# Two attention layers on eight cores: the passage from layer to layer re-dealt among the engines, with idle TensorE products while it waits

**Profiler page.** One profiled execution on the slowest core, in us unless ns is written; L12 is line 12 of the kernel. 1 busy time (PEld: TensorE's weight loads), 2 busy tenths in 40 slices (PEclk: granted clock), 3 DMA queues, 4 the chain that ended last, 5 costly groups with the idle time before them and its releaser, 6 DMA issues.

```text
span 506.4 us, 14386 instructions; the slowest of 8 cores (503.0 to 506.4 us)
## 1 busy us (share of the span) xinstructions
PE 460.5 (91%) x5272; PEld 276.2 (55%) x5272; DVE 329.2 (65%) x593; ACT 385.8 (76%) x721; POOL 303.4 (60%) x170
## 2 busy tenths in 40 slices
PE   3989998999999999899819999999989999999997
PEld 1354575557655566456404435765657556665563
DVE  2787694787678857736476677866764678473043
ACT  3957788888888897995628487887898889979730
POOL 7535577567765787774013565686567666878820
PEclk9999999999999999999957999999999999999999
DMA  7910140010000400200000100200000012000004
GB/s 180 296 25 1 30 140 3 9 35 3 2 1 22 128 2 1 66 2 3 1 0 1 42 1 23 65 2 1 23 23 1 3 23 64 1 4 1 3 22 145
DMA packets 10691, 17.74 MB, mean 35 GB/s; under 512 B 1408, under 2 KB 5504, under 8 KB 10624
## 3 DMA queue, kind: packets, MB, share of 16 engines
q1 hardware_dynamic: 10624, 16.83, 11.5%
HBM read 10.50 MB, written 2.10 MB: 25 GB/s over the span
## 4 chain that ended last, share of the span: by engine, by line
PE 70%; ACT 12%; issue 8%; DVE 5%; DMA 2%; POOL 2%; POOLq 0%; ACTq 0%; SPq 0%; DVEq 0%
PE g_bank L628 17%; PE s_bank L698 9%; PE s_bank L699 8%; PE m_bank L646 6%; PE o_bank L717 5%; PE o_bank L718 5%; PE o_bank L719 5%; ACT p_f L971 4%; ACT p_hi L972 4%; PE g_bank L653 3%; PE o_bank L646 2%; PE s_bank L653 2%; DVE maxes L1108 2%; PE g_bank L752 2%; POOL p_lo L538 2%
## 5 line engine op out<-in xcount | busy, mean ns | idle before, releaser
L538 POOL TENSOR_TENSOR p_lo<-p_f,p_hi 128x1024 f16<-128x1024 f32 x126 | 269.7, 2144 | 129.3 <-ACT p_hi L972 129.0
L971 ACT ACTIVATE p_f<-s_bank 128x512 f32<-128x512 f32 x256 | 154.5, 604 | 52.8 <-PE s_bank L699 49.4
L972 ACT ACTIVATE p_hi<-s_bank 128x512 f16<-128x512 f32 x256 | 154.5, 604 | 0.0
L1108 DVE TENSOR_REDUCE maxes<-m_bank 128x1 f32<-128x512 f32 x182 | 122.5, 686 | 35.9 <-PE m_bank L646 34.4
L698 PE MATMUL s_bank<-q_a,k_a 128*128 128x512 f16 x256 | 97.1, 379 | 12.4 <-ACT p_hi L972 7.9
L717 PE MATMUL o_bank<-v,p_hi 128*128 128x65 f16 x960 | 99.2, 194 | 1.9 <-DVE o_pair L1129 0.8
L718 PE MATMUL o_bank<-v,p_hi 128*128 128x64 f16 x960 | 99.4, 193 | 0.0
L719 PE MATMUL o_bank<-v,p_lo 128*128 128x65 f16 x960 | 99.0, 193 | 0.0
L699 PE MATMUL s_bank<-q_b,k_b 128*128 128x512 f16 x256 | 96.8, 378 | 0.0
L717 PEld LDWEIGHTS o_bank<-v,p_hi 128*128 128x128 f16 x960 | 88.5, 97 | 11.9 <-issue 4.5
L718 PEld LDWEIGHTS o_bank<-v,p_hi 128*128 128x128 f16 x960 | 88.0, 99 | 7.2
(11 more groups left out here) (216 smaller groups left out, 734.5 us busy)
## 6 DMA issues: line engine op xcount, KB each, us to landing
w_in<-w_qkv SPq DMA_DIRECT2D x5, 768.0 KB, 6.1
x_f<-x SPq DMA_DIRECT2D x8, 256.0 KB, 8.3
proj_in<-w_proj SPq DMA_DIRECT2D x4, 512.0 KB, 5.9
k_b<-k_a SPq DMA_DIRECT2D x16, 128.0 KB, 2.3
q_a<-q_a SPq DMA_DIRECT2D x16, 128.0 KB, 2.3
out<-y SPq DMA_DIRECT2D x8, 256.0 KB, 2.5
y<-w_qkv SPq DMA_DIRECT2D x2, 768.0 KB, 12.1
w_in<-w_qkv SPq DMA_DIRECT2D x4, 192.0 KB, 6.1
```

The source lines that it names most:

```text
L538: pool.tensor_tensor(p_lo[:, u % 2, mt:mt + 2, :], p_f32[:, j % RING, :].rearrange("p (t n) -> p t n", t=2), p_hi[:, u % 2, mt:mt + 2, :], ...
L971: act.activation(p_f32[:, j % RING, half_cols(T % 2)], s[:, :], ACT.Exp, scale=EXP_SCALE)
L972: act.activation(p_hi[:, u % 2, T % MT, :], s[:, :], ACT.Exp, scale=EXP_SCALE).then_inc(p_made, 1)
L1108: dve.tensor_reduce(maxes[:, h, mh, nt:nt + 1], m[:, :], AX.X, ALU.max).then_inc(max_read, 1)
```

**Starting point.**

- time before, median of 3: 507.44 us
- the profiled execution: time, and span of its slowest core (5): 507.96 us, 506.4 us
- span of the eight cores: 503.0 to 506.4 us
- TensorE (PE) busy: 460.5 us, 91%
- ScalarE (ACT) busy: 385.8 us, 76%
- VectorE (DVE) busy: 329.2 us, 65%
- GpSimd (POOL) busy: 303.4 us, 60%
- chain that ended last: PE 70%, ACT 12%, issue 8%, DVE 5%

**Computes.**

```python
def layer0(x, w_qkv, w_proj, gamma, beta):
    q, k, v = einsum('oc,bcn->bon', w_qkv, x).reshape(B, 3, 8, 64, N)   # q = [:, 0], ...
    a = softmax(einsum('bhdn,bhdm->bhnm', q, k) * 64 ** -0.5)
    out = einsum('bhnm,bhdm->bhdn', a, v).reshape(B, 512, N)
    out = einsum('oc,bcn->bon', w_proj, out)
    return group_norm(out, 8, gamma, beta, eps=1e-5) + x

def layer1(x, norm_w, norm_b, qkv_w, qkv_b, proj_w, proj_b):
    h = group_norm(x, 8, norm_w, norm_b, eps=1e-5)
    q, k, v = split(conv1x1(h, qkv_w, qkv_b), 3)
    a = softmax(einsum('bhci,bhcj->bhij', q, k) * 64 ** -0.5)
    h = einsum('bhij,bhcj->bhci', a, v)
    return x + conv1x1(h, proj_w, proj_b)
```

**Patch.** Five things are done.

- The reads of the last projected banks are dealt anew: ScalarE takes one square fewer than before, VectorE one more, in another order. `late_columns` of the right half no longer waits for all reads, and goes ahead of the left half; `late_means` takes each half when it is ready.
- `early_variance` and `factors` compute the same statistics by other terms: parts that need only early statistics are taken ahead, and the bias that only the residual of layer 1's output needs (`bias_of_x1`) is made behind the last tile.
- The tile (1, 0) and the right halves are made in float32 on ScalarE, the right halves now in the list of layer 1's opening copies: tiles 0 and 1 before copy 0, tiles 2 and 3 before copy 3. GpSimd keeps the low parts of the right halves.
- TensorE runs products whose results are not read (`keep_busy`, 256 columns each, float16): 18 before the first product of the kernel, 14 behind the first tile's products, 11 ahead of `late_means` and 22 behind it.
- ScalarE runs one tiny activation at the start, before the first weights have come.

```diff
-ACT_READS = (('y', 2, 0), ('square', 2, 0), ('y', 3, 0), ('square', 3, 0), ('turn', 1), ('y', 1, 0), ('square', 1, 0), ('y', 0, 1), ('square', 0, 1), ('y', 1, 1), ('square', 1, 1), ('y', 2, 1), ('square', 2, 1), ('y', 3, 1), ('y', 0, 0), ('square', 0, 0))
-DVE_READS = (('cross', 2, 0), ('cross', 3, 0), ('turn', 1), ('early',), ('cross', 1, 0), ('cross', 1, 1), ('cross', 0, 1), ('cross', 2, 1), ('cross', 3, 1), ('square', 3, 1), ('cross', 0, 0), ('columns', 0))
+ACT_READS = (("y", 2, 0), ("square", 2, 0), ("y", 3, 0), ("square", 3, 0), ("turn", 1), ("y", 1, 0), ("y", 0, 1),
+             ("y", 1, 1), ("y", 2, 1), ("square", 0, 1), ("y", 3, 1), ("square", 2, 1), ("square", 3, 1), ("y", 0, 0), ("square", 0, 0))
+DVE_READS = (("cross", 2, 0), ("cross", 3, 0), ("turn", 1), ("early",), ("cross", 1, 0), ("cross", 1, 1), ("cross", 0, 1),
+             ("square", 1, 0), ("cross", 3, 1), ("cross", 2, 1), ("square", 1, 1), ("columns", 1), ("cross", 0, 0),
+             ("columns", 0))
 CROSS_FIRST = ((1, 1), (3, 1))
 EARLY_SLOT = 28
+H_BY_ACT = ((1, 0), (0, 1), (1, 1), (2, 1), (3, 1))
+LOW_BY_POOL = ((0, 1), (1, 1), (2, 1), (3, 1))
+RIGHT_BEFORE_ACT = (0, 0, 3, 3)
+WARM_OPEN = (18, 14)
+WARM_NEXT = (11, 22)
...
-            return (x_low_pool, k + 1) if nh else (x_low, NH * CT + k + 1)
+            return (x_low_pool, X_LOW[k, nh]) if (k, nh) in LOW_BY_POOL else (x_low, NH * CT + X_LOW[k, nh])
+
+        def h_ready(k, nh):
+
+            return (h_made_act if (k, nh) in H_BY_ACT else h_made), H_MADE[k, nh]
...
+            pool.engine_nop().then_inc(means_filled, 1)
...
-            for k in range(CT):
-                x_rest(k)
-            pool.wait_ge(x_low_pool, CT)
+            for at in LOW_BY_POOL:
+                x_rest(*at)
+            pool.wait_ge(x_low_pool, len(LOW_BY_POOL))
             open_layer(1)
...
+                    if L == 0 and k == 0:
+                        keep_busy(m_bank[0], WARM_OPEN[1])
...
             def late_means():
 
-                pe.wait_ge(late_ready, 1)
                 means = o_bank[1][:, 5 * CT:11 * CT].rearrange("p (s c) -> p s c", c=CT)
-                for nh in range(NH):
-                    ins = pe.matmul(means, group_mean[:, :], late[:, nh, 1:7, :], start=(nh == 0), stop=(nh == NH - 1))
+                for n, nh in enumerate((1, 0)):
+                    pe.wait_ge(late_ready, n + 1)
+                    ins = pe.matmul(means, group_mean[:, :], late[:, nh, 1:7, :], start=(n == 0), stop=(n == 1))
                 ins.then_inc(late_made, 1)
 
+            def keep_busy(bank, count):
+
+                halves = group_mean[:, :].bitcast(F16)
+                for _ in range(count):
+                    pe.matmul(bank[:, 0:2 * P], halves[:, 0:P], halves[:, :], start=True, stop=True)
+
+            pe.wait_ge(means_filled, 1)
+            keep_busy(m_bank[0], WARM_OPEN[0])
             open_layer(0)
             attend(0)
             close(0)
+            pe.wait_ge(o_read, UNITS)
+            keep_busy(o_bank[0], WARM_NEXT[0])
             late_means()
+            keep_busy(o_bank[0], WARM_NEXT[1])
             open_layer(1)
             attend(1)
             close(1)
...
                 for n, (what, it, *h) in enumerate(open_acts[L]):
+                    for k in range(CT):
+                        if L and RIGHT_BEFORE_ACT[k] == n:
+                            x_round(k, 1)
+                            if (k, 1) in H_BY_ACT:
+                                normalise(k, 1)
...
+            act.wait_ge(const_step, 1)
+            act.activation(norm_a[0][:, 0:1], no_bias[:, :], ACT.Copy).then_inc(table_loaded, 1)
...
                 x_round(k, 0)
-            for k in range(CT):
-                x_round(k, 1)
-                normalise(k)
+                if (k, 0) in H_BY_ACT:
+                    normalise(k, 0)
             act.wait_ge(params_ready, 1)
...
+                sq, product, c0, rest, counts2, x_gain = (small_one(n) for n in (0, 1, 8, 9, 10, 11))
                 dve.wait_ge(early_made, 1)
                 need(link(dve.tensor_copy(em[:, :, :], o_bank[1][:, 0:5 * CT].rearrange("p (s c) -> p s c", c=CT))))
-                need(link(dve.tensor_tensor(small_one(0), em[:, 0, :], em[:, 0, :], ALU.mult)))
-                link(dve.scalar_tensor_tensor(out=small_one(8), in0=em[:, 2, :], scalar=EPS, in1=small_one(0),
-                                              op0=ALU.add, op1=ALU.subtract))
+                need(link(dve.tensor_tensor(sq, em[:, 0, :], em[:, 0, :], ALU.mult),
+                          dve.tensor_tensor(counts2, em[:, 1, :], em[:, 1, :], ALU.mult),
+                          dve.tensor_tensor(product, em[:, 0, :], em[:, 1, :], ALU.mult),
+                          dve.tensor_tensor(rest, offset[0][:, :], em[:, 0, :], ALU.subtract)))
+                link(dve.scalar_tensor_tensor(out=c0, in0=em[:, 2, :], scalar=EPS, in1=sq, op0=ALU.add, op1=ALU.subtract),
+                     dve.tensor_tensor(counts2, em[:, 4, :], counts2, ALU.subtract),
+                     dve.tensor_tensor(x_gain, em[:, 3, :], product, ALU.subtract))
...
             def late_columns(nh):
 
                 first = 0 if nh else 1
-                if nh == 0:
-                    dve.wait_ge(act_read, max(ACT_READ[what, ot, 0] for what in ("y", "square") for ot in range(CT)))
-                    dve.wait_ge(dve_read, max(DVE_READ["cross", ot, 0] for ot in range(CT)))
-                else:
-                    dve.wait_ge(act_read, len(ACT_READ))
-                    dve.wait_ge(dve_read, len(DVE_READ))
+                dve.wait_ge(act_read, max(n for it, n in ACT_READ.items() if it[2] == nh))
+                dve.wait_ge(dve_read, max(n for it, n in DVE_READ.items() if it[2] == nh))
                 link(dve.tensor_tensor(late[:, nh, 3:5, :], late[:, nh, 0:2, :], by_gain[:, first:first + 2, :], ALU.mult))
-                ins = dve.tensor_tensor(late[:, nh, 5:7, :], late[:, nh, 1:3, :], by_gain[:, 3:5, :], ALU.mult)
-                if nh:
-                    ins.then_inc(late_ready, 1)
-                else:
-                    link(ins)
+                dve.tensor_tensor(late[:, nh, 5:7, :], late[:, nh, 1:3, :], by_gain[:, 3:5, :], ALU.mult)\
+                    .then_inc(late_ready, 1)
...
-                x_mean, counts, _, x_gain, counts2 = (early_mean[:, n, :] for n in range(5))
-                sq, t1, t3, t4, u, w1, z, inverse, c0 = (small_one(n) for n in range(9))
+                x_mean, counts = early_mean[:, 0, :], early_mean[:, 1, :]
+                sq, p1p1, p1n, p1x, m1x, m1n, m1g, inverse, c0, rest, counts2, x_gain = (small_one(n) for n in range(12))
                 a, b = norm_a[0][:, :], norm_b[0][:, :]
                 dve.wait_ge(late_made, 1)
                 need(link(dve.tensor_copy(late_mean[:, :, :], means)))
                 first = link(dve.tensor_tensor(sq, m1, m1, ALU.mult))
-                second = link(dve.tensor_tensor(t1, m1, counts, ALU.mult), dve.tensor_tensor(t3, m1, x_gain, ALU.mult),
-                              dve.tensor_tensor(t4, m1, counts2, ALU.mult))
+                second = link(dve.tensor_tensor(p1p1, m_gain, m_gain, ALU.mult),
+                              dve.tensor_tensor(p1n, m_gain, counts, ALU.mult),
+                              dve.tensor_tensor(p1x, m_gain, x_mean, ALU.mult))
                 need(first)
                 dve.scalar_tensor_tensor(out=var[0][:, :], in0=s1, scalar=EPS, in1=sq, op0=ALU.add, op1=ALU.subtract)\
                     .then_inc(var_ready[0], 1)
+                third = link(dve.tensor_tensor(m1x, m1, x_gain, ALU.mult), dve.tensor_tensor(m1n, m1, counts, ALU.mult),
+                             dve.tensor_tensor(m1g, m1, gain[0][:, :], ALU.mult))
                 need(second)
-                third = link(dve.tensor_tensor(u, m_gain, t1, ALU.subtract), dve.tensor_tensor(w1, m_cross, t3, ALU.subtract),
-                             dve.scalar_tensor_tensor(out=z, in0=m_gain2, scalar=-2.0, in1=t4, op0=ALU.mult, op1=ALU.add))
+                fourth = link(dve.tensor_tensor(p1p1, m_square, p1p1, ALU.subtract),
+                              dve.tensor_tensor(p1n, p1n, m_gain2, ALU.subtract),
+                              dve.tensor_tensor(sq, sq, counts2, ALU.mult),
+                              dve.tensor_tensor(p1x, m_cross, p1x, ALU.subtract))
+                need(third)
                 dve.wait_ge(var_ready[0], 1)
-                link(dve.reciprocal(inverse, var[0][:, :]))
-                need(third)
-                fourth = link(dve.tensor_tensor(t4, z, m1, ALU.mult), dve.tensor_tensor(t1, u, u, ALU.mult),
-                              dve.tensor_tensor(t3, x_mean, u, ALU.mult))
+                link(dve.tensor_tensor(m1n, m_gain, m1n, ALU.subtract), dve.reciprocal(inverse, var[0][:, :]))
                 need(fourth)
-                fifth = link(dve.tensor_tensor(t4, m_square, t4, ALU.add), dve.tensor_tensor(w1, w1, t3, ALU.subtract))
```

(114 more changed lines are left out.)

**After the run.** The kernel now needs 0.97% less time.

The changed kernel took 502.24 us (502.05 to 502.36 us; the kernel before, beside it, 506.79 and 507.44 us). The ratio is 0.9903, with a 95% interval of 0.9874 to 0.9931: faster, by 1% and not by 2%. Executions that were some 20 us or more slower, with cores at a lower clock, are left out here and in all that follows. Run once more, beside the kernel before at 507.44 us, the same kernel took 503.43 us, ratio 0.9924 (0.9907 to 0.9941).

What follows compares the result with a forecast made beforehand. At the passage the prediction saw a serial chain, not TensorE, as the bound, then the half clock. 507.4 - 4.0 (passage) - 0.9 (opening) = 502.5 us, range 500.0 to 505.2 us.

Steps and rivals of the forecast that it cites:

- The chain: Passage from layer 0's last projection to layer 1's first product: shorter serial chain opens layer 1 some 2.3 us earlier.
- the reads dealt anew: Close of layer 0: ScalarE drops one read, right columns leave the tail; group means start about 1.3 us earlier.
- a warm clock and half of the means ahead: Group means in the passage: warm TensorE clock and half the means taken ahead give about 0.4 us.
- fewer dependent steps: From the means to the second variance and on to the norm bias: 0.6 us gained.
- The clock in layer 1's left products: Layer 1's left products: TensorE at full clock ends them at 271.4 us, not near 273.5 us; 2.0 us gained.
- VectorE's pace: Layer 1's left products: VectorE delivers the fourth left tile only at 270.13 us; full-clock TensorE would end 1.3 us later.
- a new limit: Right halves in layer 1 become the supply, ScalarE at 1.6 us a tile between its copies; 0.3 us taken back.
- The opening: Kernel opening: 4.6 us of products ran at half clock; loads and splits limit the gain, taken as 0.9 us.
- cost nothing: Idle TensorE products fill waits and should cost nothing; no time was charged for them.

Runs made afterwards that it cites:

- the gap filled: Changed kernel plus idle TensorE products between the halves of the group means and behind second variance, root and norm bias: 502.51 us, ratio 0.9909.

**Why the prediction was nearly right in time, and wrong in the clock.**

The main cause of the measured gain is the shorter serial chain between the last projection of layer 0 (TensorE's last product there) and the first product of layer 1, with TensorE waiting at its end: 14.02 us before and 11.28 us after, on the mean of the cores. That is 2.7 us of the 3.3 to 3.4 us by which the passage got shorter, the stretch from that last projection to the fourth maximum of layer 1. Another 0.6 us comes from ScalarE's order behind it. The forecast was 502.5 us; measured were 502.24 us, and 503.43 us when the kernel ran again.

- **The chain: right, and sized a little low.** The prediction took 1.3 us for the reads dealt anew, 0.4 us for a warm clock and half of the means ahead, 0.6 us for fewer dependent steps: 2.3 us. Measured: 2.03 us up to the copy of the late means and 0.70 us in the small steps. With the lists of reads as before and all else changed, 1.4 us of it came back (5.66 us instead of 4.27 us) and the kernel took 504.88 us, beside 507.06 us for the kernel before. The steps from copy to norm bias took 5.18 us before and 4.48 us in every kernel that has the new terms.
- **The clock in layer 1's left products: the step that failed.** The prediction was that TensorE, held warm by the idle products, would end the 24 products on the left halves 2.0 us earlier, bound by VectorE's fourth tile. Measured: 7.46 us before, 7.35 and 7.50 us after, nothing. The 22 idle products end long before the first real one. On three of the eight cores they took 2.56 us, TensorE then rested for 4.7 us, and the clock fell to 1.2 GHz in that rest. On the other five it had fallen already at 251 to 254 us, in or behind shorter rests of 0.73 and 1.11 us; the idle products took 3.9 to 4.2 us there, the clock came back, and it fell again around the first real product, behind a rest of 3.0 to 3.3 us. Either way 8 to 14 of the 24 products ran at the half clock, as 6 to 14 had before. With all the idle products taken out, this stretch took 7.53 us, and the kernel 503.11 us. With the rests filled by idle products that wait for the variance, its root and the bias, and by some between the halves of the group means, every core ran it at 2.4 GHz in 6.4 us. The prediction should have set the end of the idle products against the start of the real ones.
- **Its size was off as well.** A warm clock is worth 1.1 us there on the mean core (7.46 us to 6.40 us), half of what was forecast. VectorE's pace was in the forecast. But the 2.0 us were read off one core, which had 8.09 us, the longest of the eight; on that core it would be 1.7 us. The other 0.3 us is that the fourth tile came 4.96 us behind the first product, and not 4.80 us as before, and that TensorE ended 0.1 us later behind it than was reckoned.
- **The same term would have been worth nothing without another part of the change.** Before, a core whose clock came back early (6.49 us for the left products) waited 1.55 us for ScalarE's copy at the first maximum of layer 1, and a core at 8.09 us did not wait. From first product to first maximum both took 11.5 us. ScalarE made all the right halves ahead of its copies. The prediction saw the right halves as a new limit and took off 0.3 us; putting them between the copies gave 0.6 us. With them ahead of the copies again the wait was back, first product to first maximum took 11.6 us on each core, and the kernel took 503.84 us.
- **The opening: over-sized.** The forecast was 0.9 us for products at the full clock. The clock was full for all but 0 to 4 of its 36 products, but the tiles of x and their splits come at their own pace, and on one core TensorE waited 1.27 and 0.75 us for them. The opening alone on the kernel before gave 506.96 us, ratio 0.9989 (0.9976 to 1.0002), and 0.1 us, give or take 0.3 us, on the mean of the cores. Nor did its idle products cost nothing, as the prediction had it: every kernel that has them shows stalls of TensorE near 71 us at one and the same product, 0.2 to 0.7 us on the mean core, and no kernel without them does.
- **That the sum held is in good part luck.** Forecast: 2.3 + 2.0 - 0.3 + 0.9 = 4.9 us. Found, on the mean of the cores: 2.7 for the chain, nothing clear for the clock, 0.6 for the right halves, 0.3 us in layer 1's later stretch, whose cause stays open, and 0.1 us (not clear of zero) for the opening, together 3.7 us. When the kernel ran again, its mean core was 3.5 us faster than before and its time 4.0 us. The clock and the opening, 2.9 us of the forecast, gave next to nothing, and terms that it had too low or not at all made up for over half of it. The rest of the 5 us that were measured first is about 1 us of luck in layer 0: its profiled execution reaches the last projection at 248.31 us on the mean core, the second one at 249.15 us, the kernel before at 249.21 us.

The Trainium skill, "TensorE: Matmul & The Clock Gate", section "What's actually happening", says that the throttled clock is the default and activity releases it, and that the point of release moves from run to run because the monitor isn't tied to the kernel's start. The traces agree on the spread: between 8 and 14 of the 24 left products ran at the half clock, core by core, in the same execution of the changed kernel. No run here shows its cause.

**What to carry to other kernels.**

Idle products that end early keep no clock: end them at the operand that the real product waits for, gated by the semaphores of the chain, leave no rests of a microsecond between them, and read in the granted clock of every core whether it held. Read the size of a clock term off the mean core, not off the slowest. Before counting a faster stretch as gain, add it to the wait behind it: if the sum is the same on cores of different clock, something else sets it (here ScalarE's list). Where one engine waits at the end of a chain of small steps, shortening the chain passed to the end of the kernel almost whole here.

**What the runs showed of the hardware that was not expected.**

- On single cores TensorE stands still for 0.8 to 1.8 us in layer 0 with nothing to wait for that the profile shows. Core 7 of the kernel with the gap filled:

```profile
71.01 0.22 PE L645 MATMUL g_bank<-w_lo,x_hi 128*128 128x128 f16 x1
72.64 0.22 PE L645 MATMUL g_bank<-w_hi,x_lo 128*128 128x128 f16 x1 [1.42 <-issue]
```

  It stood so near 71 us, where a stretch of dense DMA ends, on 1 core of 8 in the changed kernel (0.87 us), on 4 in its second execution (4.9 us together), and on 2, 3 and 4 with the gap filled, the right halves first and the old reads. All these stalls, and shorter ones of 0.3 to 0.7 us, also with the opening alone (4 cores), come ahead of one and the same product, the 546th of TensorE's program. In the kernel before and in the one without idle products TensorE's program is 32 products shorter up to there. Its 546th product comes at 71.9 to 74.8 us, behind the dense DMA, and no core stalls. So the place of the stall hangs on the position in TensorE's own program, and the idle products of the opening moved that position. That its instructions come late there is likely, and not shown. On the mean core the stall costs 0.2 us in the changed kernel and 0.7 us in its second execution, which is 0.5 us of the 0.84 us between the two at the last projection.
- In the kernel before, five cores waited 1.2 to 1.7 us near 82 us for the small transfer of the shift rows, and in no other kernel any core did, not even with the opening alone. Core 5:

```profile
85.66 0.38 PE L698 MATMUL s_bank<-q_a,k_a 128*128 128x512 f16 x1 [1.71 <-DMA q_b<-shift_rows]
```

  One execution of the kernel before was profiled, so whether this is its habit or a draw is open. Since it is gone with the opening alone, no later part of the change is needed for that.
- Short bursts of idle products did not hold the clock on every core. In the changed kernel TensorE ran 1.36 us of them, rested 0.73 us, ran the first group means, rested 1.11 us and went on; the clock fell in or ahead of the next burst on 5 of 8 cores, and on 2 of 8 in its second execution. With the 1.11 us cut to 0.23 us it fell on none of 8.
